# ScalarE normalises and scales, GpSimd adds the branches, small parameters load apart

## The diff under test

- In the statistics and top-32 stages the layer norm moves from VectorE (subtract, multiply) to ScalarE (scale and bias). The bias, minus mean times reciprocal deviation, is computed for all tiles at once: GpSimd multiplies, ScalarE negates.
- `combine` leaves VectorE. ScalarE scales the sparse product out of PSUM (`act_ffn_in`), and GpSimd adds the gated product and then the scaled one to x, in two additions.
- The small parameters (convolution weights and biases, gamma, beta) get SBUF space of their own and are loaded at the start of the kernel; TensorE, ScalarE and VectorE enter the statistics stage without waiting for the loads of the big weights, and the rows of the linear bias are prepared after the stage.

```diff
...
 GATE = dict(g_xn=4, g_tp=4, g_te=4, g_part=1, g_pe=1, g_lg=1, g_cp=1)
...
         ve_all = sb("ve_all", [P, TILES])
+        neg_all = sb("neg_all", [P, TILES])
         eps_c = sb("eps_c", [P, TILES])
+        cw = sb("cw", [P, 2, 4])
+        cb = sb("cb", [P, 2])
+        gam = sb("gam", [P, 2])
+        bet = sb("bet", [P, 2])
         att, sb = scope()
...
         wk = work.enter_context(nc.sbuf_tensor("wk", [P, C, D], F32))
...
         lb = sb("lb", [P, 2, D])
...
             pool.tensor_tensor(ve_all[:], mv_all[:, :, 1], eps_c[:], ALU.add).then_inc(sem("all_ve"), 1)
-            pool.wait_ge(sem("all_ve"), layer + 1)
+            pool.wait_ge(sem("all_ve"), 2 * layer + 1)
             pool.tensor_tensor(rs_all[:], ve_all[:], expo[:], ALU.pow).then_inc(sem("all_rs"), 1)
+            if layer == 0:
+                pool.wait_ge(sem("all_rs"), 1)
+                pool.tensor_tensor(ve_all[:], mv_all[:, :, 0], rs_all[:], ALU.mult).then_inc(sem("all_ve"), 1)
         def doubled(eng, ahead, body):
...
         def dve_stats(dve):
-            def normalise(g, par):
-                for t in range(GT):
-                    hold(dve, "t_tp", at(STAT, "t_tp", g, t + 1))
-                    dve.tensor_scalar(fxn[:, t, :], tile_of(xr, g, t), mv_all[:, bass.ds(g * GT + t, 1), 0],
-                                      rs_all[:, bass.ds(g * GT + t, 1)], ALU.subtract, ALU.mult)\
-                        .then_inc(sem("t_xn"), 1)
...
                 hold(dve, "t_te", at(STAT, "t_te", g, 2 * GT))
...
                         .then_inc(sem("t_gs"), 1)
-            dve.wait_ge(sem("all_rs"), 1)
-            doubled(dve, normalise, convolve)
+            doubled(dve, lambda g, par: None, convolve)
...
             for t in range(GT):
...
                 mm.then_inc(sem("t_tp"), 1)
+        def act_normalise(act, g, t):
+            tile = bass.ds(g * GT + t, 1)
+            return act.activation(fxn[:, t, :], tile_of(xr, g, t), ACT.Identity, bias=neg_all[:, tile],
+                                  scale=rs_all[:, tile])
         def act_stats(act):
+            def normalise(g, t):
+                hold(act, "t_tp", at(STAT, "t_tp", g, t + 1))
+                act_normalise(act, g, t).then_inc(sem("t_xn"), 1)
...
                                    ACT.Copy).then_inc(sem("t_te"), 1)
+                    if not (isinstance(g, int) and g == GROUPS - 1):
+                        normalise(g + 1, t)
...
                     act.activation(xc[n][:, bass.ds(g * GW, GW)], ge[:, n, :], ACT.Copy).then_inc(sem("t_cp"), 1)
+            act.wait_ge(sem("all_ve"), 2)
+            act.activation(neg_all[:], ve_all[:], ACT.Copy, scale=-1.0).then_inc(sem("all_neg"), 1)
+            act.wait_ge(sem("all_neg"), 1)
+            for t in range(GT):
+                normalise(0, t)
...
         def dve_batch_norm(dve):
...
             pool.wait_ge(sem("f_xb"), at(FFN, "f_xb", g, t + 1))
+            hold(pool, "full_free", at(FFN, "full_free", g, t + 3))
+            pool.tensor_tensor(tile_of(xr, g, t), tile_of(xr, g, t), ftmp[:, t % 2, :], ALU.add)\
+                .then_inc(sem("f_in"), 1)
+            pool.wait_ge(sem("f_in"), at(FFN, "f_in", g, t + 1))
...
                 .then_inc(sem("f_x"), 1)
...
             act.activation(fxsT[:], bank[t % 2][:], ACT.Copy).then_inc(sem("s_te"), 1)
+        def act_ffn_normalise(act, g, t):
+            hold(act, "f_xs", at(FFN, "f_xs", g, t + 1))
+            act_normalise(act, g, t).then_inc(sem("f_xn"), 1)
+        def act_ffn_in(act, g, t):
+            act.wait_ge(sem("in_done"), at(FFN, "in_done", g, t + 1))
+            act.wait_ge(sem("f_rc"), at(FFN, "f_rc", g, t + 1))
+            act.wait_ge(sem("f_x"), at(FFN, "f_x", g, t + 1))
+            act.activation(fsm[:, t % 2, :], bank[6 + t % 2][:], ACT.Identity, bias=0.0, scale=frc[:, t % 2, 1:2])\
+                .then_inc(sem("f_sum"), 1)
...
                 act.wait_ge(sem("f_tp"), at(FFN, "f_tp", g, i + 1))
...
                     act_sparse_turned(act, *one)
+                two = earlier(g, before, t, 2)
+                if two:
+                    act_ffn_in(act, *two)
                 if t == 0:
+                    act_ffn_normalise(act, g, GT - 1)
                     turned(3)
+                elif following is not None:
+                    act_ffn_normalise(act, following, t - 1)
...
                     act_gelu(act, following)
...
                 act_sparse_turned(act, g, GT - 1)
+                act_ffn_in(act, g, GT - 2)
+                act_ffn_in(act, g, GT - 1)
...
             act.activation(lbr[0:1, :, :], lb[0:1, :, :], ACT.Copy).then_inc(sem("bias_hi"), 1)
-        def dve_bias_rows(dve):
+        def dve_bias_zero(dve):
...
             dve.memset(one_r[:].bitcast(F32), 1.0).then_inc(sem("bias_zero"), 1)
+        def dve_bias_rows(dve):
...
         def dve_ffn(dve):
-            def normalise(g, t):
-                hold(dve, "f_xs", at(FFN, "f_xs", g, t + 1))
-                dve.tensor_scalar(fxn[:, t, :], tile_of(xr, g, t), mv_all[:, bass.ds(g * GT + t, 1), 0],
-                                  rs_all[:, bass.ds(g * GT + t, 1)], ALU.subtract, ALU.mult)\
-                    .then_inc(sem("f_xn"), 1)
...
                 dve.wait_ge(sem("full_done"), at(FFN, "full_done", g, t + 1))
+                dve.wait_ge(sem("f_x"), at(FFN, "f_x", g, t + 1))
...
                                          ALU.mult, ALU.mult).then_inc(sem("full_free"), 1)
-            def combine(g, t):
-                dve.wait_ge(sem("full_free"), at(FFN, "full_free", g, t + 3))
-                dve.wait_ge(sem("in_done"), at(FFN, "in_done", g, t + 1))
-                dve.wait_ge(sem("f_x"), at(FFN, "f_x", g, t + 1))
-                dve.scalar_tensor_tensor(fsm[:, t % 2, :], bank[6 + t % 2][:], frc[:, t % 2, 1:2], ftmp[:, t % 2, :],
-                                         ALU.mult, ALU.add).then_inc(sem("f_sum"), 1)
-            def top(g, before, t, upcoming):
+            def top(g, before, t):
                 last = [0, 0]
...
                     ins.then_inc(sem("f_top"), 1)
-                one, two = earlier(g, before, t, 1), earlier(g, before, t, 2)
+                one = earlier(g, before, t, 1)
...
                         if k == 0:
...
                         then(n, dve.match_replace(Wk[:, n, k % 2, :], m8[:, k % 2, n, :], src, GONE))
-                    if k == 0 and two:
-                        combine(*two)
-                    if k == 1:
-                        if upcoming:
-                            normalise(*upcoming)
-                        if one:
-                            gated(*one)
+                    if k == 1 and one:
+                        gated(*one)
...
                         dve.wait_ge(sem("f_ex"), at(FFN, "f_ex", g, 2 * t + 4))
+                        if earlier(g, before, t, 2):
+                            dve.wait_ge(sem("f_sum"), at(FFN, "f_sum", g, t + 1))
                         dve.reciprocal(frc[:, t % 2, :], fsum[:]).then_inc(sem("f_rc"), 1)
-            def group(g, before, following):
+            def group(g, before):
                 steps[0] = 0
-                top(g, before, 0, (g, GT - 1))
-                for t in range(1, GT):
-                    top(g, before, t, (following, t - 1) if following is not None else None)
+                for t in range(GT):
+                    top(g, before, t)
             steps = [0]
-            for t in range(GT - 1):
-                normalise(0, t)
-            group(0, None, 1)
-            with dve.Fori(1, GROUPS - 1) as g:
-                group(g, g - 1, g + 1)
-            group(GROUPS - 1, GROUPS - 2, None)
-            combine(GROUPS - 1, GT - 2)
+            group(0, None)
+            with dve.Fori(1, GROUPS) as g:
+                group(g, g - 1)
             gated(GROUPS - 1, GT - 1)
-            combine(GROUPS - 1, GT - 1)
         def sp_experts(sp):
...
             load_qo(0)
+            for n, (a, b_, g_, be_) in enumerate([(so_cw, so_cb, so_g, so_be), (si_cw, si_cb, si_g, si_be)]):
+                sp.dma_start(cw[:, n, :], a).then_inc(sem("bn_in"), 16)
+                sp.dma_start(cb[:, n:n + 1], b_.rearrange("(p a) -> p a", a=1)).then_inc(sem("bn_in"), 16)
+                sp.dma_start(gam[:, n:n + 1], g_.rearrange("(p a) -> p a", a=1)).then_inc(sem("bn_in"), 16)
+                sp.dma_start(bet[:, n:n + 1], be_.rearrange("(p a) -> p a", a=1)).then_inc(sem("bn_in"), 16)
...
                          pad_row[:].unsqueeze(1).broadcast_to([P, SLOT_TILES, ROW])).then_inc(sem("slots_zeroed"), 16)
...
             sp.wait_ge(sem("att0_over"), 5)
-            for n, (a, b_, g_, be_, l_, lb_) in enumerate([(so_cw, so_cb, so_g, so_be, so_lw, so_lb),
-                                                           (si_cw, si_cb, si_g, si_be, si_lw, si_lb)]):
-                sp.dma_start(cw[:, n, :], a).then_inc(sem("ffn_in"), 16)
```

(25 more changed lines are left out.)

## What the kernel has to compute

```python
def _gated_bottleneck(x2d, conv_w, conv_b, gamma, beta, lin_w, lin_b):
    xc = jnp.einsum('ngf,gf->ng', x2d.reshape(n, g, 4), conv_w) + conv_b      # g = 128
    mean = jnp.mean(xc, axis=0)                        # over all 4096 rows
    var = jnp.mean((xc - mean) ** 2, axis=0)
    xn = (xc - mean) * jax.lax.rsqrt(var + BN_EPS) * gamma + beta
    return jax.nn.gelu(xn, approximate=False) @ lin_w.T + lin_b

score_out = softmax(_gated_bottleneck(x, so_...))      # 512 scores a row
s_v_out, s_i_out = jax.lax.top_k(score_out, 32)
full = x @ weight
out_branch = full at the 32 places s_i_out, times s_v_out, zero elsewhere
score_in = softmax(_gated_bottleneck(x, si_...))
x_sparse = x at the 32 places of the top 32 of score_in, times their scores, zero elsewhere
in_branch = x_sparse @ weight
return out_branch + in_branch + bias
# and around it: x = x + ffn(_layernorm(x))
```

## The kernel as it stood

| what | value |
|---|---|
| time, median of 3 runs | 2229.09 us |
| the profiled execution, its own time | 2226.91 us |
| its span in the trace | 2225.0 us, granted TensorE clock 0.922 |
| busy share of the span: TensorE, VectorE | 85%, 58% |
| busy share of the span: ScalarE, GpSimd | 30%, 26% |
| the chain that ended last | TensorE 57%, VectorE 16%, issue 15%, GpSimd 5%, ScalarE 4% |
| statistics stage | 719.65 to 784.84 us |
| top-32 stage | 787.03 to 1218.00 us |

### One profiled run, no edit

The page is one execution under the profiler, slowest core; times in us unless marked ns, Lnnn a source line. Parts: engine busy times, 40 slices in busy tenths (PEclk is TensorE's granted clock), DMA queues, the critical chain, the costliest instruction groups (busy, mean ns, idle before and its releaser), DMA issues.

```text
span 2225.0 us, 24843 instructions
## 1 busy us (share of the span) xinstructions
PE 1881.1 (85%) x6786; PEld 911.2 (41%) x6787; DVE 1288.3 (58%) x2630; ACT 677.6 (30%) x1302; POOL 586.1 (26%) x522
## 2 busy tenths in 40 slices
PE   5699899999984479889887689999999987269997
PEld 3344444444432433334333344444444434134443
DVE  5666756666433989999997544444544333224443
ACT  3144335333541443333332322232222322101110
POOL 1134324333441025454445120011101001321111
PEclk9799999999997579999999889999999998679999
DMA  9100110000003000000000000000000005332220
GB/s 322 57 29 7 34 34 29 6 16 10 16 0 98 9 1 1 1 1 1 1 0 28 16 0 1 1 0 1 0 1 0 1 1 205 119 119 81 78 79 34
DMA packets 45153, 79.85 MB, mean 36 GB/s; under 512 B 14334, under 2 KB 18430, under 8 KB 43136
## 3 DMA queue, kind: packets, MB, share of 16 engines
q1 hardware_dynamic: 39376, 61.92, 8.6%
q0 software_dynamic: 5680, 16.85, 2.0%
HBM read 51.60 MB, written 28.98 MB: 36 GB/s over the span
## 4 chain that ended last, share of the span: by engine, by line
PE 57%; DVE 16%; issue 15%; POOL 5%; ACT 4%; DVEq 1%; DMA 1%; SPq 0%; ACTq 0%; POOLq 0%
PE bank L510 9%; PE bank L616 8%; PE bank L1447 6%; PE bank L1463 3%; DVE mtmp L819 3%; PE bank L588 3%; PE bank L593 3%; PE bank L591 2%; PE bank L557 2%; PE bank L594 2%; DVE m L1203 2%; PE bank L527 2%; DVE Wk L1212 2%; POOL sorted_tokens L1427 1%; PE bank L563 1%
## 5 line engine op out<-in xcount | busy, mean ns | idle before, releaser
L510 PE MATMUL bank<-xnT,wq 128*128 128x512 f32 x512 | 250.3, 624 | 4.2 <-DVE mtmp L819 1.5
L328 POOL TENSOR_TENSOR probs<-probs,mk_a 128x512 f32<-128x512 f32 x128 | 163.0, 1301 | 261.9 <-ACT probs L702 261.8
L616 PE MATMUL bank<-wo,attnT 128*128 128x512 f32 x512 | 224.8, 592 | 0.0
L1447 PE MATMUL bank<-w_in,mxT 128*128 x312 | 142.5, 600 | 2.1 <-DVE mxT L1513 2.1
L510 PEld LDWEIGHTS bank<-xnT,wq 128*128 128x128 f32 x512 | 94.2, 196 | 120.9 <-issue 114.3
L616 PEld LDWEIGHTS bank<-wo,attnT 128*128 128x128 f32 x512 | 96.6, 191 | 109.7 <-issue 104.8
L350 POOL TENSOR_TENSOR rcl<-rc,rch 128x256 fp32r<-128x256 f32 x32 | 23.3, 729 | 436.6 <-ACT rch L764 436.6
L702 ACT ACTIVATE probs<-bank 128x512 f32<-128x512 f32 x160 | 88.3, 596 | 136.3 <-PE bank L563 99.5
L795 DVE SCALAR_TENSOR_TENSOR ql<-bank,bq,qh 128x512 fp32r<-128x512 f32 x32 | 24.0, 751 | 180.3 <-ACT qh L687 180.3
L704 ACT ACTIVATE probs<-bank 128x512 f32<-128x512 f32 x160 | 87.7, 597 | 131.9 <-PE bank L563 104.2
L1212 DVE MATCH_REPLACE8 Wk<-m,Wk 128x512 f32<-128x512 f32 x192 | 127.8, 671 | 0.0
(11 more groups left out here) (233 smaller groups left out, 3573.5 us busy)
## 6 DMA issues: line engine op xcount, KB each, us to landing
sorted_tokens<-pad_row SPq DMA_DIRECT2D x1, 10062.0 KB, 38.1
x_res<-sorted_tokens SPq DMA_DIRECT2D x39, 258.0 KB, 2.7
x_res<-in_x SPq DMA_DIRECT2D x8, 1024.0 KB, 5.4
w_in<-in_w_in SPq DMA_DIRECT2D x8, 1024.0 KB, 14.7
w_down<-in_w_down SPq DMA_DIRECT2D x8, 512.0 KB, 14.7
mk_t<-in_mask SPq DMA_DIRECT2D x8, 308.0 KB, 2.9
wk<-in_wk SPq DMA_DIRECT2D x2, 1024.0 KB, 8.5
wv<-in_wv SPq DMA_DIRECT2D x2, 1024.0 KB, 9.8
```

Source lines behind the costliest of these rows:

```text
L328: pool.tensor_tensor(pr[:, u % 10, :], pr[:, u % 10, :], (mk_a if j < 4 else mk_b)[:], ALU.add)\
L510: mm = pe.matmul(qm(u)[:], wq[:, c, P * q:P * q + P], xnT[:, c, :], start=(c == 0), stop=(c == C - 1), skip_group_check=True)
L616: mm = pe.matmul(out_bank(t)[:], attnT[:, q, P * t:P * t + P], wo[:, q, :], start=(q == 0), stop=(q == QUADS - 1))
L1447: mm = pe.matmul(bank[2 + j][:], txT[:, j, P * c:P * c + P], w_in_sb[:, bass.ds(e * (C * D) + c * D, D)], start=(c == 0), stop=(c == C - 1))
```

## Forecast, written ahead of the run

TensorE was taken as the top-32 stage's new bound, VectorE's relief there being capped at 39 us. 11 (entry) + 10 (statistics) + 39 - 1 (early loads) = 59, so 2229 becomes 2170 us, range 2150 to 2195.

## On the chip

New time over old: 0.9733, so faster.

The changed kernel takes 2167.91 us (median of 4 runs, 2165.86 to 2170.41), against 2229.2 us for the kernel before on the same chip: a ratio of 0.9733, 95% interval 0.9711 to 0.9755. The profiled execution took 2170.41 us, its span is 2168.3 us.

What follows compares the result with a forecast made beforehand.

Steps and rivals of the forecast that it cites:

- the largest term: Top-32 stage: 39 us saved, with TensorE taken as the new bound.
- Entry: Entry of the statistics stage: with small parameters already on the chip, TensorE starts near 708.5, about 11 us sooner.
- Statistics stage: Four normalisations leave VectorE; ScalarE's ten passes make a group about 6.5 us instead of 8.0, saving some 10 us.
- Top-32 stage: VectorE's relief alone would end it near 373 us; TensorE, busy 380.88 at clock 0.93, holds it at about 392.
- TensorE's order: Top-32 stage: TensorE's order holds, given beside its busy time as a reason it cannot follow VectorE; no separate size.
- 30.1 and 23.6 us of VectorE passes: Top-32 stage: normalisation and combination leave VectorE, with part of their waits about 58 us in all.
- The way to the other side: Top-32 stage: ScalarE's new passes delay exponentials about 2.5 us a tile, 80 in all; kernel near 2250; slower 0.03.
- Early loads: First stage: the eight small loads put early may cost 1 us.

## Review

### Why the time was predicted well, and one step of it was wrong

The time was forecast at 2170 us and came out at 2167.91, but the reason given for the largest term, TensorE's busy time as the new bound of the top-32 stage, did not hold. That this term came out right was luck.

**The main cause of the 61 us** is VectorE's relief in the top-32 stage, whose layer norm and combination went to ScalarE and GpSimd. The stage fell from 430.97 to 392.93 us. With both parts put back on VectorE the kernel took 2200.11 us, 32 more than the changed kernel, and the stage 30.1 us more. VectorE is busy 402 us of that stage with both passes on it and 353 without. The other 8 of the 38 us are not the moved passes themselves: the kernel before has 10.2 us of VectorE's idle time at five starts of a group, where its loop jumps back and the profile names nothing waited for, and with both parts back in the changed kernel there is none. Why is open.

**Entry: 11 us forecast, 11.1 measured.** The small loads were moved to the start of the kernel and the wait for the big ones behind the statistics stage. With both undone, the entry took 15.9 us instead of 7.5, and the kernel 2179.72 us. So 8.4 us are the loads; the 2.8 left are put down to the bias rows by the trace alone.

**Statistics stage: 10 forecast, 8.2 measured.** The step was that VectorE's four normalisations leave every group and ScalarE's ten passes then set 6.5 us a group. The groups came out at 6.3 us (VectorE's convolutions start at 719.33, 725.65 and 731.98 us), and ScalarE has only 0.3 us of idle time a group left. What was mis-sized is the number of groups: before, the first two were normalised ahead of the first convolution, so only six of the eight intervals fell from 8.0 to 6.3 us, 9.9 us in all. The fill before the first convolution grew from 4.8 to 6.6 us, since ScalarE must normalise there too. One normalising pass took 0.82 us on ScalarE, and 0.54 us on VectorE before. The Trainium skill, "Trainium Architecture — The Big Picture", in the table of the five engines, warns that simple arithmetic is slower on ScalarE than on VectorE; the trace agrees with these two numbers.

**Top-32 stage: 39 forecast, 38.0 measured, for a wrong reason.** The prediction said "I take TensorE as the new bound", from TensorE's 380.88 busy us, and put the stage at about 392. The failed step is reading busy time as a floor. Part of it was the low clock: for the same 960 matrix products the changed kernel has 360.25 us at 0.98. And the amount of TensorE's work does not bound the stage. With the group's fourth transpose moved ahead of the sparse product, and TensorE's work otherwise the same, the stage fell by 11.1 us to 381.87 and the kernel to 2158.35 us. What holds the changed kernel is a loop of orders. TensorE makes that transpose behind the sparse product, ScalarE must copy it before it takes the exponentials of what the search has left, and GpSimd and then VectorE wait for those. The prediction had named TensorE's order beside its busy time; the order is in the loop. The amount counts as far as it stands ahead of that transpose: with half of the full product left out, a group at full clock took 45.6 us instead of 47.3, for 6.4 us less of busy TensorE. Over the stage most of this was lost to dips of the clock, and it fell by 4.1 us.

**The two moves do not add.** The prediction counted 30.1 and 23.6 us of VectorE passes as one sum and capped it. With the layer norm alone put back on VectorE the kernel takes 2170.0 us, hardly different from 2167.91; with the combination alone back, 2180.68; with both, 2200.11. At clock 1.00 a group of four tiles takes 47.3 us in the changed kernel, 47.9 and 48.0 with one part back, and 50.3 with both. In the last VectorE is busy all the time; in the others it waits in part for the loop, and the first part put back mostly fills those waits. Over the stage the layer norm cost 3.7 us and the combination 12.9. Two groups of 51.1 us at clock 0.93, instead of 48.0, are 6.4 of the 9.2 us between them; why the clock dipped there is open.

**The way to the other side** named the right danger, ScalarE's fixed order ahead of the exponentials, with a wrong size. That wait is worth about 11 us, not 80, and it hangs on one copy a group, of the fourth transpose, that the kernel before had too; there VectorE was so loaded that it hardly showed (2.5 us of wait for the selected weights in all).

**Early loads: 1 us forecast, none shown.** Attention of layer 0 ended between 700.3 and 706.5 us in six kernels with early loads, at 701.0 and 703.3 in two without. The 4.3 us by which it ended later in the changed kernel's profile is of that size.

### What to carry to other kernels

An engine's busy time at a lowered clock is no floor for a stage (380.88 us of TensorE's became 360.25 here), and two engines busy 94% of a steady stretch each are no proof that either bounds it: look for one wait that comes back once a period, and follow it through each engine's program order to the instruction that stands in front. When two pieces of work leave the same engine, ask what each gives alone, since the first may reach the next limit by itself; here the layer norm's move on top of the other was worth 3.7 us of stage. Compare periods at the same clock: whole stages mix what the edit does with what the clock does. Loads that a stage does not use should not be waited for at its entry, here 8.4 us.

### What the runs showed of the hardware

TensorE's granted clock was not expected to rise when the stage got tighter. In the kernel before, TensorE paused once in most groups for GpSimd's selected rows. This is one such pause, and the stretches around it:

```profile
989.30 0.91 PE L1054 MATMUL bank<-ident,fxs 128*128 128x128 f32 x3 [3.27 <-POOL fxs L1022]
```

```profile
984.00:990.00 6.00, 2.73 (x8) 1.27 (x7) 6.00 (x16) 4.01 (x7) 3.28 (x3) 0.87 0.00 0
990.00:998.00 8.00, 8.00 (x12) 2.80 (x11) 7.73 (x18) 1.42 (x3) 3.14 (x4) 0.50 0.01 2
```

Behind a pause of 3.27 us the clock stood at 0.50, which is 1.2 GHz, for 8 us, though TensorE was busy all that time. In the changed kernel the longest pause from 800 to 1150 us is 1.2 us and the clock 1.00. With both parts put back on VectorE, pauses of up to 3.3 us and a clock of 0.50 behind them came back, and leaving half of the full product out brought them too. The Trainium skill, "TensorE: Matmul & The Clock Gate", section "Why this matters for your kernels", says that idle gaps between bursts of matmuls drop the clock to half. The trace agrees in the main, but the longest pause does not tell by itself whether the clock falls. With half of the product out, a pause of 3.31 us up to 1045.60 us had a dip behind it, and one as long up to 1092.77 us had none. With the combination back, two groups on end have one pause of 1.9 us each for GpSimd's rows; the first keeps the clock at 1.00, the second dips.

What a dip costs can be read from such pairs. With the combination back a group took 47.96 us at 1.00 and 51.14 at 0.93; with both parts back, 50.30 at 1.00 and 53.50 at 0.90. Not every dip costs that: with both back another group took 50.68 us at 0.97. So some of what a relieved VectorE gained came by way of TensorE's clock. An estimate from the groups at 1.00, 50.3 against 47.3 us, is 24 us for VectorE's passes themselves, of the 30.1 by which both parts lengthen the stage.

The layer norm pass on VectorE took 542 ns in the statistics stage, where GpSimd was idle, and 944 ns in the top-32 stage, where GpSimd was busy 201.60 of 430.97 us. That the two contend fits, but no run isolated it, and GpSimd's share alone does not order the runs: with the layer norm alone back on VectorE the pass took 687 ns beside 242.67 us of busy GpSimd, with both parts back 1024 ns beside 201.58.
